# Another order of loads, weight splits and projections in the first microseconds of an attention and feed-forward kernel

## The edit

- Loads: the identity, the two small columns and a new column `below` come in one load, then the second weight piece, then the decay row (128 KB), then weight pieces 2 and 3 (256 KB each), and only then x of unit 1 (128 KB). The triangle is no longer loaded but made by a comparison on VectorE.
- The turn of unit 0 is taken chunk by chunk: chunk 0 goes through its own PSUM bank (7) as soon as it is normalised; its high and low halves are made before those of chunk 1.
- 12 warming products stand ahead of it in place of 16, and 3 behind it in place of 4.
- The projections of unit 0 run as qk0, qk1, kv0 ahead of slot 0, then kv1 and qk2 in slot 0, kv2 and qk3 in slot 1, kv3 in slot 2 (before: qk0, kv0, qk1, kv1; qk2, kv2; qk3, kv3).
- ScalarE makes the high halves of pieces 1 and 2 right behind the turned rows, ahead of the keys of qk0, and that of piece 3 behind the keys of qk1; VectorE makes the low halves of pieces 1 and 2 ahead of the queries of qk0. Before, piece 2 came behind the keys, queries and values of group 0.
- Unit 1's norm, turn and projections start one or two slots later.

```diff
 CHUNK0_OF_LAST = {WO: 7, LN2A: 7, LN2B: 8, XT2: 12}
+FIRST_PROJ = (0, 0, 0, 1, 1, 2, 2, 3)
+FIRST_ORDER = [("qk", 0), ("qk", 1), ("kv", 0), ("kv", 1)]
+SECOND_LATER = {LN1: 2, XT: 2, PROJ: 2, PROJ + 1: 2, PROJ + 2: 1, PROJ + 3: 1, PROJ + 4: 1}
 LN_STEPS = {"ln1": 7, "ln2a": 8, "ln2b": 7, "ln3": 8}
...
         if PROJ <= off < PROJ + 2 * NG:
-            return FIRST_SLOT + 2 + max(0, (off - PROJ) // 2 - 1)
-    if u == 1 and off in (LN1, XT, PROJ):
-        off += 1
+            return FIRST_SLOT + 2 + FIRST_PROJ[off - PROJ]
+    if u == 1:
+        off += SECOND_LATER.get(off, 0)
     return u * ITEMS + MOVED.get(u, {}).get(off, off)
...
         out += [(u, kind, n) for kind, n, at in steps if at == slot]
-    return sorted(out, key=lambda f: f[1] == "xt" or f[1] == "xt2" and f[0] < U - 1)
+    return sorted(out, key=lambda f: (f[1] == "xt" or f[1] == "xt2" and f[0] < U - 1, FIRST_ORDER.index(f[1:]) if f[0] == 0 and f[1:] in FIRST_ORDER else NG))
 
...
 PLACE = placed()
-WARM_START, WARM_XT = 16, 4
+WARM_START, WARM_XT = 12, 3
 
...
 
-TABLES = [("ident", P), ("kappa", NC), ("eps_t", NC), ("tri", P), ("kappa_row", T), ("gain", T)]
-FIRST_TABLES = P + 2 * NC + P + TU
+TABLES = [("ident", P), ("kappa", NC), ("eps_t", NC), ("below", 1), ("kappa_row", T), ("gain", T)]
+FIRST_TABLES = P + 2 * NC + 1
+SECOND_TABLES = FIRST_TABLES + TU
 
...
     k = DECAY ** -np.arange(T, dtype=np.float64)
-    r, t = np.arange(P)[:, None], np.arange(P)[None, :]
     tok_kappa = k.reshape(NC, P).T
-    out = {"tri": (r <= t).astype(np.float64), "gain": np.broadcast_to(1.0 / k, (P, T)), "kappa_row": np.broadcast_to(k, (P, T)),
-           "kappa": tok_kappa, "eps_t": EPS * tok_kappa ** 4, "ident": np.eye(P)}
+    out = {"gain": np.broadcast_to(1.0 / k, (P, T)), "kappa_row": np.broadcast_to(k, (P, T)), "kappa": tok_kappa, "eps_t": EPS * tok_kappa ** 4,
+           "ident": np.eye(P), "below": tok_kappa[:, 0] * DECAY ** 0.5}
     return np.concatenate([out[n].reshape(P, w) for n, w in TABLES], 1).astype(np.float32)
...
             at += width
-        ident, kappa, eps_t, tri, kappa_row, gain = (view[n] for n, _ in TABLES)
+        ident, kappa, eps_t, below, kappa_row, gain = (view[n] for n, _ in TABLES)
+        tri = sb("tri", [P, P])[:]
         low_top, flag, held = sb("low_top", [P, 2 + 2 * NM]), sb("flag", [1, 1]), sb("held", [P, 1])
...
 
-        s_ident, s_table, s_scale, s_last = sem("ident_loaded"), sem("tables_loaded"), sem("scales_loaded"), sem("last_weights_loaded")
+        s_ident, s_rows, s_scale, s_last = sem("first_tables_loaded"), sem("decay_rows_loaded"), sem("scales_loaded"), sem("last_weights_loaded")
         s_wo, s_w3s = sem("output_weights_loaded"), sem("last_weights_scaled")
-        s_table2 = sem("late_tables_loaded")
+        s_table2, s_tri = sem("late_tables_loaded"), sem("triangle_made")
+        s_first, s_first_t, s_first_hi = sem("first_rows_normalised"), sem("first_rows_turned"), sem("first_rows_hi")
         s_hi, s_split = sem("weights_hi"), sem("weights_split")
...
             sp.dma_start(raw[0][1], raw[0][0]).then_inc(s_raw[0], 16)
-            sp.dma_start(ident, tables[:, 0:P]).then_inc(s_ident, 16)
+            sp.dma_start(table[:, :FIRST_TABLES], tables[:, :FIRST_TABLES]).then_inc(s_ident, 16)
             sp.dma_start(raw[1][1], raw[1][0]).then_inc(s_raw[1], 16)
-            sp.dma_start(table[:, P:FIRST_TABLES], tables[:, P:FIRST_TABLES]).then_inc(s_table, 16)
-            sp.dma_start(x_all[:, 1], x[:, 1]).then_inc(s_x1, 16)
+            sp.dma_start(table[:, FIRST_TABLES:SECOND_TABLES], tables[:, FIRST_TABLES:SECOND_TABLES]).then_inc(s_rows, 16)
             for n in (2, 3):
                 sp.dma_start(raw[n][1], raw[n][0]).then_inc(s_raw[n], 16)
-            sp.dma_start(table[:, FIRST_TABLES:], tables[:, FIRST_TABLES:]).then_inc(s_table2, 16)
+            sp.dma_start(x_all[:, 1], x[:, 1]).then_inc(s_x1, 16)
+            sp.dma_start(table[:, SECOND_TABLES:], tables[:, SECOND_TABLES:]).then_inc(s_table2, 16)
             for slot in range(2, 11):
...
                     src, which, t = (xn, "ln1", s_xt) if kind == "xt" else (xn2, "ln2b", s_xt2)
+                    first = (u, kind) == (0, "xt")
+                    if first:
+                        pe.wait_ge(s_first, 1)
+                        nc.tensor.transpose(f_v[OT_BANK][:, 0, :], src[:, 0, :], ident).then_inc(s_first_t, 1)
                     pe.wait_ge(s_ln[which], LN_STEPS[which] * (u + n + 1))
-                    for c in range(NCU)[chunks(u, n)] if kind == "xt2" else range(NCU):
+                    for c in range(NCU)[chunks(u, n)] if kind == "xt2" else range(first, NCU):
                         m = nc.tensor.transpose(f_v[f][:, c, :], src[:, c, :], ident)
...
                 f = fill_bank(u, kind, n)
-                if kind == "xt":
+                if (u, kind) == (0, "xt"):
+                    act.wait_ge(s_first_t, 1)
+                    fn(xt[0][:, 0:P], ps_f[OT_BANK][:, 0:P], ACT.Copy).then_inc(s_first_hi, 1)
+                    act.wait_ge(s_xt, 1)
+                    fn(xt[0][:, P:], ps_f[f][:, P:TU], ACT.Copy).then_inc(s_xhi, 1)
+                elif kind == "xt":
                     act.wait_ge(s_xt, u + 1)
...
                         high_half(1)
-                    if f in ((0, "kv", 0), (0, "kv", 1)):
-                        high_half(2 + f[2])
+                        high_half(2)
+                    if f == (0, "qk", 1):
+                        high_half(3)
                 if slot == start_of(U - 1, XT2):
...
                     m = ts(dst[:, c, :], src[:, c, :], mv[:, i, c, 0:1], rstd[:, i, c:c + 1], ALU.subtract, ALU.mult)
+                    if (u, name, c) == (0, "ln1", 0):
+                        m.then_inc(s_first, 1)
                 m.then_inc(s, 1)
...
                 f = fill_bank(u, kind, n)
-                if kind == "xt":
+                if (u, kind) == (0, "xt"):
+                    dve.wait_ge(s_first_hi, 1)
+                    tt(xt[1][:, 0:P], ps_f[OT_BANK][:, 0:P], xt[0][:, 0:P].bitcast(F32), ALU.subtract)
+                    dve.wait_ge(s_xhi, 1)
+                    tt(xt[1][:, P:], ps_f[f][:, P:TU], xt[0][:, P:].bitcast(F32), ALU.subtract).then_inc(s_xlo, 1)
+                elif kind == "xt":
                     dve.wait_ge(s_xhi, u + 1)
...
                 elif kind == "qk":
-                    if u == 0 and n == 0:
-                        dve.wait_ge(s_table, 16)
+                    if u == 1 and n == 0:
+                        dve.wait_ge(s_table2, 16)
                     dve.wait_ge(s_kt, NG * u + n + 1)
...
                 if slot == 0:
-                    dve.wait_ge(s_table, 16)
+                    dve.wait_ge(s_tri, 1)
                 i0, i1, i2 = (item(slot, lag) for lag in range(3))
                 for norm in norms(slot):
-                    if slot not in (0, chunk0_first, chunk0_norm):
+                    if slot not in (1, chunk0_first, chunk0_norm):
                         moments(*norm)
...
                 for f in fills(slot):
-                    if f[1] == "qk" and f[0]:
+                    if f[1] == "qk":
                         fill(*f)
...
                 for f in fills(slot):
-                    if (f[1] != "qk" or f[0] == 0) and f[0:2] not in ((U - 2, "h1"), (U - 3, "w3")) and f != (U - 1, "xt2", 0):
+                    if f[1] != "qk" and f[0:2] not in ((U - 2, "h1"), (U - 3, "w3")) and f != (U - 1, "xt2", 0):
                         fill(*f)
                     if f == (0, "xt", 0):
+                        dve.wait_ge(s_ident, 16)
+                        dve.wait_ge(s_rows, 16)
+                        ts(tri, kappa_row[:, 0:P], below, None, ALU.is_ge).then_inc(s_tri, 1)
                         low_half(1)
-                    if f == (0, "qk", 0):
-                        moments(*norms(0)[0])
                         low_half(2)
+                if slot == 0:
+                    moments(*norms(1)[0])
                 for n in pieces_of_slot(slot - 1):
...
                 if slot == FIRST_SLOT + 2:
-                    pool.wait_ge(s_table, 16)
+                    pool.wait_ge(s_ident, 16)
                 i1, i3 = item(slot, 1), item(slot, 3)
```

## What the kernel has to compute

```python
def _hla_forward(x, Wq, Wk, Wv, Wo):          # H = 16 heads, DK = 32, GAMMA = 0.99
    def step(carry, qkv):
        S_K, C_QV, G = carry
        q_t, k_t, v_t = qkv
        C_prev = GAMMA * C_QV
        k_C = jnp.einsum('bhk,bhkv->bhv', k_t, C_prev)
        G = GAMMA * G + k_t[..., :, None] * k_C[..., None, :]
        S_K = GAMMA * S_K + k_t[..., :, None] * k_t[..., None, :]
        C_QV = C_prev + q_t[..., :, None] * v_t[..., None, :]
        S_C = jnp.einsum('bhij,bhjv->bhiv', S_K, C_QV)
        o_t = jnp.einsum('bhk,bhkv->bhv', q_t, S_C - G)
        return ((S_K, C_QV, G), o_t)
    _, outs = jax.lax.scan(step, (S_K0, C_QV0, G0), (q, k, v))
    return outs.transpose(1, 0, 2, 3).reshape(Bs, Ts, H * DV) @ Wo

# x: (16, 512, 128) float32
x = x + _layernorm(_L0_attn_ref(_layernorm(x), Wq, Wk, Wv, Wo))
# feed-forward: silu(x w1) * (x w2), then two 512x512 layers with gelu, then w3; weights in {-1, 0, 1}
x = x + _layernorm(_L0_ffn_ref(_layernorm(x), w1_w, w1_s, ..., w3_w, w3_s))
```

## Where the time went without the edit

| | value |
|---|---|
| median of 3 runs | 187.82 us (187.6 to 187.85) |
| the profiled execution | 186.28 us |
| its span, slowest core | 184.4 us |
| TensorE matmul busy | 173.5 us (94%) |
| VectorE, ScalarE, GpSimd busy | 133.2, 103.4, 36.9 us |
| share of TensorE in the chain that ended last | 85% |
| mean granted TensorE clock, by core | 0.989 to 0.996 |
| a weight piece's high half on ScalarE (L610), low half on VectorE (L787) | 0.62, 0.68 us |
| copy of 256 columns on ScalarE (kt, L551), 256 columns scaled on VectorE (qs, L753) | 0.38, 0.42 us |
| TensorE matmul busy from 18 to 20 us, 20 to 25 us, 25 to 30 us of the span | 1.75, 5.00, 5.00 us |

### Its profile

One profiled execution on the slowest core, in us unless ns is written; L12 is line 12 of the kernel. 1 busy time (PEld: TensorE's weight loads), 2 busy tenths in 40 slices (PEclk: granted clock), 3 DMA queues, 4 the chain that ended last, 5 costly groups with the idle time before them and its releaser, 6 DMA issues.

```text
span 184.4 us, 8423 instructions; the slowest of 8 cores (183.0 to 184.4 us)
## 1 busy us (share of the span) xinstructions
PE 173.5 (94%) x3604; PEld 149.1 (81%) x3604; DVE 133.2 (72%) x416; ACT 103.4 (56%) x261; POOL 36.9 (20%) x72
## 2 busy tenths in 40 slices
PE   7998999999999899999999999999999999699960
PEld 2476888888898688789988898889888879599960
DVE  2577577898868998877888334982999688577553
ACT  3264566776665545454665537648523386689420
POOL 0023112245132421401220202210222111101100
PEclk9999999999999999999999999999999999999996
DMA  5881432132102000000000000000000000000100
GB/s 111 162 264 60 91 110 96 60 123 60 16 7 60 0 7 5 0 4 4 5 5 0 4 4 4 4 4 5 4 4 4 30 4 0 4 0 2 32 32 32
DMA packets 4839, 6.55 MB, mean 36 GB/s; under 512 B 576, under 2 KB 2752, under 8 KB 4800
## 3 DMA queue, kind: packets, MB, share of 16 engines
q1 hardware_dynamic: 4800, 5.98, 11.9%
HBM read 5.45 MB, written 0.52 MB: 32 GB/s over the span
## 4 chain that ended last, share of the span: by engine, by line
PE 85%; DVE 7%; issue 4%; ACT 2%; POOLq 0%; POOL 0%; DVEq 0%
PE ps L308 13%; PE ps L309 12%; PE ps L354 10%; PE ps L414 8%; PE ps L402 7%; PE ps L307 7%; PE ps L341 6%; PE ps L462 4%; PE ps L382 4%; PE ps L425 3%; PE ps L373 2%; PE ps L488 2%; PE ps L389 2%; PE ps L358 1%; PE ps L325 1%
## 5 line engine op out<-in xcount | busy, mean ns | idle before, releaser
L876 POOL TENSOR_TENSOR root<-ve,minus_half 128x2 f32<-128x2 f32 (+1 forms) x18 | 12.6, 700 | 67.8 <-DVE ve L710 42.3
L817 DVE TENSOR_TENSOR pm<-ps,table 128x512 f32<-128x512 f32 x32 | 22.0, 688 | 2.4 <-PE ps L414 1.5
L824 DVE TENSOR_TENSOR wt<-ps,table 128x512 f32<-128x512 f32 x32 | 21.8, 680 | 0.0
L354 PE MATMUL ps<-pm,kkv 128*32 128x128 f32 x512 | 20.6, 279 | 0.4 <-DVE pm L817 0.4
L628 ACT ACTIVATE pds<-ps 128x320 f32<-128x320 f32 (+1 forms) x32 | 13.5, 420 | 10.9 <-PE ps L354 6.0
L897 POOL TENSOR_TENSOR kkv<-kkv,table 128x256 f32<-128x256 f32 x16 | 10.6, 660 | 43.0 <-ACT kkv L559 41.2
L807 DVE TENSOR_TENSOR pds<-pds,table 128x128 f32<-128x128 f32 x32 | 9.7, 302 | 12.3 <-ACT pds L628 12.2
L559 ACT ACTIVATE kkv<-ps 128x512 f32<-128x512 f32 x16 | 9.6, 597 | 14.4 <-PE ps L309 14.4
L354 PEld LDWEIGHTS ps<-pm,kkv 128*32 128x32 f32 x512 | 12.0, 109 | 6.6 <-issue 5.6
L402 PE MATMUL ps<-qs,kt 32*128 32x128 f32 x256 | 16.1, 321 | 0.0
L308 PE MATMUL ps<-gel_lo,wh_hi 128*128 128x256 f32 x64 | 15.4, 283 | 0.0
(11 more groups left out here) (125 smaller groups left out, 502.8 us busy)
## 6 DMA issues: line engine op xcount, KB each, us to landing
kkv<-w_qk SPq DMA_DIRECT2D x2, 256.0 KB, 5.2
kkv<-w_kv SPq DMA_DIRECT2D x2, 256.0 KB, 6.3
gel<-w SPq DMA_DIRECT2D x2, 256.0 KB, 8.8
pre<-h SPq DMA_DIRECT2D x2, 256.0 KB, 2.9
oe<-h SPq DMA_DIRECT2D x2, 256.0 KB, 3.2
x<-h SPq DMA_DIRECT2D x2, 256.0 KB, 2.7
out<-outt SPq DMA_DIRECT2D x4, 128.0 KB, 2.0
table<-tables SPq DMA_DIRECT2D x1, 384.0 KB, 8.9
```

Of the source, the lines that this page charges most:

```text
L354: m = mm(x_v[rows(h), cols(part)], kkv[:, b, g, cu, part, rows(h)], pm[:, n % 2, h, :], start=(c == 0 and part == 0), stop=True, skip_grou ...
L817: tt(pm[:, n % 2], a_v, lower, ALU.mult).then_inc(s_m, 1)
L824: tt(wt[:, n % 2], w_v, lower, ALU.mult).then_inc(s_wt, 1)
L876: tt(root[:, i, cs], ve[:, i, cs], minus_half[:, cs], ALU.pow).then_inc(s_root[name], 1)
```

## On the chip

Run time went up by 0.75%.

| | before | changed |
|---|---|---|
| median of 20 runs | 187.81 us (186.91 to 189.71) | 190.26 us (187.29 to 212.52) |
| ratio to the kernel before, 95% interval | 1 | 1.0075 (1.0045 to 1.0105) |
| span by core, cores at the full clock | 183.0 to 184.4 us (all 8) | 184.3 to 185.5 us (cores 0, 1, 2, 4, 5) |
| span by core, cores that ran at half the clock for a while | none | 187.6, 189.0, 188.4 us (cores 6, 3, 7) |

The changed kernel is slower by 0.75%, about 1.4 us, by the ratio.

What follows compares the result with a forecast made beforehand. TensorE was taken to bound the kernel from 20 us: 1.3 us won, less 0.6 us idle and 0.1 us for VectorE, left 0.6 us (1.3 us had piece 2 landed at 8.7 us). It said 0.8 us: 187.0 us, range 186.2 to 188.0.

Steps and rivals of the forecast that it cites:

- The first projection 1.3 us earlier: Start of TensorE's work: twelve warming products end near 6.05 us, so the first projection moves from 8.90 to near 7.6 us.
- The wait for weight piece 2: 0.6 us more idle time: Ahead of the first keys: ScalarE waits for piece 2, TensorE idles 2.2 us, old gaps of 1.6 us go; net 0.6 us.
- the idle time that was to go in return: TensorE's old gaps between the first projection and the second item's scores, about 1.6 us, were to vanish.
- The gain of the start, 0.6 to 0.8 us: Net gain from the first work: the terms left 0.6 us, and the prediction said 0.8 us.
- The forecast's other case: Piece 2 lands at 8.7 us, not near 9.6 us; the gain would be 1.3 us.
- "The rest is bound by TensorE and passes the gain on.": From 20 us on TensorE is busy without a gap, so the start's gain of 0.6 us reaches the end.
- The strongest way to the other side: Piece 2 lands late, TensorE idles over 3 us behind its first projections, clock falls: 188.6 us; chance of slower 0.14.

## Looking back

### Why the prediction was wrong

The forecast was 187.0 us, 0.8 us faster; the change made the kernel 0.75% slower, about 189.2 us by the ratio (median 190.26 us).
The second cause took away the gain that the forecast counted on, and is as large: the wait for weight piece 2, with TensorE's idle time and the fallen clock that came of it. With the piece split later, the addresses as in the changed kernel, the ratio was 0.9993 (0.9960 to 1.0025), that is 1.5 us below the changed kernel. Either cause taken away brings the kernel back to the time before; it needs both to be gone for it to be faster. The steps, one by one:

- **The first projection 1.3 us earlier.** Nearly right on the core it was read from (8.90 us before, 7.75 us after), wrong for the chip. On cores 0 and 1 the turn had to wait for the load of the identity until 7.37 and 7.67 us, and over all cores the first projection moved from 8.4 us to 8.1 us. The warming products were not what bound there.
- **The wait for weight piece 2: 0.6 us more idle time.** This term was sized wrong. The mechanism was right: ScalarE stood still for that load (1.97 us on one core) before it copied the first keys, and TensorE, which was to idle for 2.2 us, idled 2.56 us there. But the idle time that was to go in return was counted as 1.6 us and was 0.84 us in that core's rows, so that 1.7 us were lost and not 0.6 us, and by the ninth item's mask, VectorE's ninth masking of scores, the core was where it had been (42.19 us before, 42.16 us after). The piece's split began there at 10.23 us, where I had put its landing near 9.6 us, and on the eight cores between 9.1 and 11.0 us; on the three cores that suffered most the gap was 2.8, 3.0 and 3.6 us. With the split moved behind the first queries the gap on that core shrank to 0.4 us.
- **The gain of the start, 0.6 to 0.8 us.** By the ninth item's mask the cores at full clock were only 0.3 us ahead. With the late split and the old addresses they were 1.2 us ahead. (The forecast's other case, piece 2 landing at 8.7 us, comes to 1.5 us and not 1.3 us by its own terms; its 0.8 us lay between the two cases.)
- **"The rest is bound by TensorE and passes the gain on."** This is the step that failed outright. The rest is bound by TensorE, but its pace was taken as given, and it was not: the same products in the same order at the same clock took over 1.1 us more. The diff had the reason in its table widths (a column more, a tile moved out of the table), and I read those for their loads only.
- **The strongest way to the other side** was a long gap and then a fallen clock, 188.6 us. It happened on three of eight cores in the profiled execution, which ended 2 to 4 us behind the others; the split of piece 2 had begun there as late as 11.0 us. Over 19 runs 78 of 152 cores had a mean granted clock of 0.986 or less, as cores with such a fall have, against 25 of 328 in the kernel before. With eight more warming products in the gap it was 2 of 80 (ratio 1.0040, 1.0004 to 1.0076). With the addresses put back, so that this way stood alone, the median was 188.29 us, near its price. I gave it a small chance because one core's trace kept its clock through shorter gaps; on eight cores, of which the slowest counts, it should have had more.

With both causes taken away (piece 2 split later, tiles at their old addresses) the order of the first work is worth what the forecast said and more: 185.40 us, ratio 0.9866 (0.9810 to 0.9921), from four runs. That is no success of the forecast, which was made for a kernel with the early split.

### What to carry to other kernels

A change of any tile's size can move all tiles behind it, and the pace of a stream of products can hang on their addresses; compare the spacing of the same products in a late stretch before any story of the changed stretch is believed, and hold the addresses still while an order is being tested. An engine that runs its instructions in order should make the copies that others wait for before it turns to a load that may be late. Where the slowest of eight cores counts, read a start by all eight.

### What the runs showed of the hardware

- The pace of the 128x128 by 256-column products with rounded float32 operands hangs on where their tiles lie in SBUF. From the mask of item 21 to the last mask (on VectorE, near 95 and 151 us), a stretch with the same products in the same order, it took 55.14 us with the tiles at their first place, 55.70 us with them 32 bytes higher, 55.85 us with 64 bytes. In all three every tile meets the rule that the Trainium skill states ("SBUF — State Buffer", Operand start alignment): an operand starts at a multiple of its element's size; the page adds that this is about legality and not speed, and here the spacing of the products differed by 4% (113.6 and 118.2 ns). The place is not all: at the first place three of eight cores took 117.8 ns a product, and five 113.3 ns, in the 64 products near 163 us. Which of the tiles matters was not tried (the weight halves did not move), and why one place is better is not shown.
- The clock does not follow from the length of one gap alone. In the changed kernel a core idle for 2.6 us kept 2.4 GHz, and cores idle for 2.8, 3.0 and 3.6 us fell to 1.2 GHz for some 3 to 7 us. In other variants cores fell behind gaps of 1.4, 1.6 and 1.7 us, and one fell at 7.4 us at the end of a wait of 2.05 us for the identity's load. The Trainium skill ("TensorE: Matmul & The Clock Gate", HAM oscillation) tells of waits for loads between bursts of products that bring the clock down; the rows agree for the wait for piece 2.
- Loads of the same program land far apart on the eight cores: in one execution of the changed kernel the first table load held the turn back until 7.67 us on core 1, while on core 3 the turn ran at 6.18 us.
